# Two stages of a two-layer network: an elementwise product and a skip term change engines, and VectorE's instructions change order in attention

**Trace summary.** One profiled execution on the slowest core, in us unless ns is written; L12 is line 12 of the kernel. 1 busy time (PEld: TensorE's weight loads), 2 busy tenths in 40 slices (PEclk: granted clock), 3 DMA queues, 4 the chain that ended last, 5 costly groups with the idle time before them and its releaser, 6 DMA issues. The chain is left out here.

```text
span 3157.6 us, 58678 instructions
## 1 busy us (share of the span) xinstructions
PE 2698.2 (85%) x18432; PEld 2175.3 (69%) x18433; DVE 2070.4 (66%) x3405; ACT 1638.0 (52%) x4184; POOL 1599.8 (51%) x1473
## 2 busy tenths in 40 slices
PE   5788888888859757999989998699999999289978
PEld 1677777777847416777767777488888888278856
DVE  2798897988955557888888887344444444234455
ACT  1878887888734205888878888311111111033322
POOL 0699998999966534555555554211212121370053
PEclk7899999999979858999999998899999999599989
DMA  3122122212233511111111110321222121565477
GB/s 124 55 84 65 60 82 82 71 53 70 75 107 120 193 28 54 48 48 49 54 49 48 62 41 15 129 63 46 77 78 71 67 77 47 196 206 165 159 237 227
DMA packets 144297, 282.87 MB, mean 90 GB/s; under 512 B 19650, under 2 KB 21186, under 8 KB 143884
## 3 DMA queue, kind: packets, MB, share of 16 engines
q1 hardware_dynamic: 131764, 238.48, 23.2%
q0 software_dynamic: 12256, 40.90, 4.0%
HBM read 188.77 MB, written 90.55 MB: 88 GB/s over the span
## 5 line engine op out<-in xcount | busy, mean ns | idle before, releaser
L352 POOL TENSOR_TENSOR state_out<-state,c_row 128x512 f32<-128x512 f32 x512 | 656.9, 1317 | 68.8 <-DVE state L523 46.1
L523 DVE TENSOR_TENSOR_SCAN state<-decay,drive_ps 128x512 f32<-128x512 f32 x512 | 599.7, 1205 | 89.3 <-PE drive_ps L650 65.5
L1400 POOL TENSOR_TENSOR a_prob<-a_prob,a_inv 128x512 f32<-128x512 f32 x256 | 291.8, 1140 | 299.0 <-DVE a_inv L1597 299.0
L1473 ACT ACTIVATE a_prob<-a_prob,a_top 128x128 f32<-128x128 f32 x1024 | 397.2, 394 | 69.9 <-DVE a_top L1583 68.7
L437 ACT ACTIVATE decay<-delta,a_neg 128x512 f32<-128x512 f32 x512 | 355.3, 715 | 80.1 <-DVE state L523 79.6
L661 PE MATMUL y_ps<-ssm_ident,state_out 128*128 128x128 f32 x2048 | 318.7, 282 | 50.3 <-POOL state_out L352 40.5
L661 PEld LDWEIGHTS y_ps<-ssm_ident,state_out 128*128 128x128 f32 x2048 | 237.5, 144 | 110.0 <-POOL state_out L352 89.5
L2068 ACT CAST f_a_hi<-f_turned 128x512 fp32r<-128x512 f32 x64 | 34.5, 589 | 379.0 <-PE f_turned L2288 379.0
L431 ACT ACTIVATE u_times_b<-delta_xT,bT 128x512 f32<-128x512 f32 x320 | 228.1, 713 | 5.9 <-PE drive_ps L652 5.8
L652 PE MATMUL drive_ps<-ssm_ident,u_times_b 128*128 128x128 f32 x1280 | 202.4, 284 | 24.9 <-ACT u_times_b L431 13.3
L650 PE MATMUL drive_ps<-diag_b,delta_xT 128*128 128x128 f32 x1536 | 206.5, 278 | 7.2 <-issue 4.3
(11 more groups left out here) (362 smaller groups left out, 6765.7 us busy)
## 6 DMA issues: line engine op xcount, KB each, us to landing
c_row<-scratch_c_rows SPq DMA_DIRECT2D x128, 256.0 KB, 3.2
m_x<-scratch_sorted_h SPq DMA_DIRECT2D x72, 256.0 KB, 2.7
scratch_sorted_y<-m_y SPq DMA_DIRECT2D x72, 256.0 KB, 2.3
x_in<-in_x_rows SPq DMA_DIRECT2D x8, 1024.0 KB, 5.8
x_res<-in_x_rows SPq DMA_DIRECT2D x8, 1024.0 KB, 6.5
scratch_x<-x_res SPq DMA_DIRECT2D x8, 1024.0 KB, 5.5
b_x<-scratch_x SPq DMA_DIRECT2D x8, 1024.0 KB, 7.4
scratch_z<-b_z SPq DMA_DIRECT2D x8, 1024.0 KB, 5.2
```

Of the source, the lines that this page charges most:

```text
L352: nc.gpsimd.tensor_tensor(out_n[:, i % RING], state[:, i % RING], c_row[:, n % 4], ALU.mult).then_inc(s["out_done"], 1)
L523: nc.vector.tensor_tensor_scan(state[:, slot], decay[:, slot], drive_ps[bank_of(i)][:], 0.0, ALU.mult, ALU.add).then_inc(s["scan_done"], 1)
L1400: nc.gpsimd.tensor_tensor(prob[:, i], prob[:, i], inv[:, i].rearrange("p (a k) -> p a k", k=1).broadcast_to([P, 4, P]), ALU.mult).then_inc ...
L1473: last = nc.scalar.activation(prob[:, i, k], prob[:, i, k], ACT.Exp, scale=-1.0, bias=top[:, i, k:k + 1], accum_out=sums[:, i, k:k + 1])
```

**Timings so far.**

| what | value |
|---|---|
| median of 3 runs | 3154.42 us (3152.91 to 3155.86) |
| the profiled execution, its own time | 3159.36 us |
| span in its trace | 3157.6 us |
| TensorE busy | 2698.2 us (85%) |
| VectorE busy | 2070.4 us (66%) |
| ScalarE busy | 1638.0 us (52%) |
| GpSimd busy | 1599.8 us (51%) |
| granted clock, mean | 0.927 |
| GpSimd busy, state space, 310 to 410 us | 92.66 of 100 us |
| VectorE busy, same stretch | 89.55 of 100 us |
| VectorE busy, attention, 1600 to 1700 us | 87.04 of 100 us |

**Task.**

```python
# stage 1: x is (8, 512, 512); h is the modulated layer norm of x
dbc = einsum('bld,od->blo', x, W_in)
delta_lr, Bm, Cm = split(dbc, [64, 80])
delta = softplus(delta_lr @ W_dt.T + b_dt)
delta_A = exp(delta[..., None] * A)                      # 16 states
delta_B_x = delta[..., None] * Bm[:, :, None, :] * x[..., None]
h = scan(a2 * a1, a2 * b1 + b2)                          # along the 512 steps
y = einsum('bldn,bln->bld', h, Cm) + x * D               # x * D is the skip term
x1 = x + ga * y
...
# stage 3: block-causal attention, 32 heads of 16, blocks of 128
x2 = x1 + gb * z
g = rmsnorm(layernorm(x2) * (1 + ca) + sa)
q, k, v = rope(g @ w_q), rope(g @ w_k), g @ w_v
attn = softmax(mask(q @ k.T * scale))
r1 = h + (attn @ v) @ w_o
```

**Modification.** In the state space, VectorE's product of `gated_h` with the skip weights goes, with its buffer and its semaphore; at the start VectorE makes four diagonal matrices of those weights instead, and TensorE multiplies `gated_h` by them where it used to transpose the product. The product `u` of delta and input moves from GpSimd to VectorE, each one unit after the sum that completes delta. In attention, `ctx_low` comes two VectorE instructions later, and `centre` is split: its first instruction now stands ahead of `invert(T, t, 5)`, the rest (`modulate`) behind it.

```diff
 # state space
-    skip_out = m.sb("skip_out", [P, 2, SEQ])
+    skip_diag = m.sb("skip_diag", [P, KT, P])
...
-    NCONST = 4
+    NCONST = 4 + KT
...
 # GpSimd
-        def u_of(f, par, j):
-            pool.wait_ge(s["delta_done"], f * KT + j + 1)
-            at_least(pool, s["misc_full"], f * PIECES)
-            nc.gpsimd.tensor_tensor(u[:, j], delta[:, par, j], gated_h[:, par, j], ALU.mult).then_inc(s["u_done"], 1)
...
-                for j in range(KT):
-                    u_of(0, 0, j)
...
-                if more and i in (30, 32, 34, 36):
-                    u_of(b + 1, 1 - par, (i - 30) // 2)
...
 # ScalarE, turned_x
-                at_least(act, s["skip_done"], (f - 1) * KT)
+                at_least(act, s["skip_summed"], (f - 1) * KT)
...
 # VectorE
+        for j in range(KT):
+            nc.vector.tensor_scalar(skip_diag[:, j], ident[:], skip[:, j:j + 1], None, ALU.mult).then_inc(s["const_set"], 1)
...
+        def u_of(f, par, j):
+            dve.wait_ge(s["delta_done"], f * KT + j + 1)
+            at_least(dve, s["misc_full"], f * PIECES)
+            nc.vector.tensor_tensor(u[:, j], delta[:, par, j], gated_h[:, par, j], ALU.mult).then_inc(s["u_done"], 1)
...
-        def skip_of(b, par, j):
-            at_least(dve, s["skip_summed"], b * KT + j - 1)
-            nc.vector.tensor_scalar(skip_out[:, j % 2], gated_h[:, par, j], skip[:, j:j + 1], None,
-                                    ALU.mult).then_inc(s["skip_done"], 1)
...
+                for j in range(KT):
+                    u_of(0, 0, j)
...
-                if i in (10, 11, 18, 19):
-                    skip_of(b, par, (10, 11, 18, 19).index(i))
...
                     if i in (27, 29, 31, 33):
                         add_soft(b + 1, 1 - par, (i - 27) // 2)
+                    if i in (28, 30, 32, 34):
+                        u_of(b + 1, 1 - par, (i - 28) // 2)
...
 # TensorE
-        def sum_skip(b, j):
-            pe.wait_ge(s["skip_done"], b * KT + j + 1)
+        def sum_skip(b, par, j):
             for t in range(TT):
-                last = nc.tensor.matmul(y_ps[t][:, j * P:(j + 1) * P], skip_out[:, j % 2, t * P:(t + 1) * P], ident[:],
-                                        start=False, stop=False, is_transpose=True, skip_group_check=True)
+                last = nc.tensor.matmul(y_ps[t][:, j * P:(j + 1) * P], gated_h[:, par, j, t * P:(t + 1) * P], skip_diag[:, j],
+                                        start=False, stop=False, skip_group_check=True)
...
-                if i in (13, 14, 21, 22):
-                    sum_skip(b, (13, 14, 21, 22).index(i))
+                if i in (14, 15, 21, 23):
+                    sum_skip(b, par, (14, 15, 21, 23).index(i))
...
 # attention, VectorE
             nc.vector.scalar_tensor_tensor(out=h[:, tf], in0=x2[:, tf % 2], scalar=mv[:, 0:1], in1=rep[:, par, 1],
                                            op0=ALU.subtract, op1=ALU.mult).then_inc(s["centred"], 1)
+
+        def modulate(F, tf, par):
             dve.wait_ge(s["centred"], F + 1)
             dve.wait_ge(s["rstd_done"], F + 1)
...
                 masked(T, t, 6)
+                masked(T, t, 7)
+                least(T, t, 6)
                 if edge != 0:
                     ctx_low(T - 1)
-                masked(T, t, 7)
-                least(T, t, 6)
                 least(T, t, 7)
...
                     statistics(*ahead[:2])
+                    centre(*ahead, par ^ ((t + 3) // TT))
                 invert(T, t, 5)
                 if edge is None or edge < TILES - 3:
-                    centre(*ahead, par ^ ((t + 3) // TT))
+                    modulate(*ahead[:2], par ^ ((t + 3) // TT))
```

More of the change, by code:

```diff
@@ L234, in state_space @@
         "scaled_done", "c_stored", "c_in0", "c_in1", "c_in2", "c_in3", "diag_done", "decay_done", "drive_full", "scan_done", "out_done",
-        "skip_done", "skip_summed", "summed", "x_added")}
+        "skip_summed", "summed", "x_added")}
     block = m.ctx.enter_context(nc.Block())
@@ L1611, in _ @@
         centre(0, 0, 0, 0)
+        modulate(0, 0, 0)
         make_g(0, 0)
@@ L1615, in _ @@
         centre(1, 1, 0, 0)
+        modulate(1, 1, 0)
         g_low(0)
@@ L1623, in _ @@
         centre(2, 2, 0, 0)
+        modulate(2, 2, 0)
         def batch(b, par, last):
```

**Effect.** New time over old: 0.9961, so close to no change.

| what | before | after |
|---|---|---|
| median, us (11 runs each, same session) | 3155.49 (3152.31 to 3163.30) | 3143.37 (3140.72 to 3148.85) |
| ratio after / before | | 0.9961, 95% interval 0.9953 to 0.9969 |
| profiled execution, own time, us | 3159.36 | 3143.14 |
| span in its trace, us | 3157.6 | 3141.4 |

The kernel became 12.1 us faster, 0.39%, where 34 us were forecast. The measured time, 3143.37 us, lies just inside the forecast range (up to 3144 us), but the gain is about a third of the one forecast.

What follows compares the result with a forecast made beforehand. It took GpSimd as busiest in the state space, VectorE next, and VectorE as pacing attention. About 26 us (3.5 us a batch times 7.5) and 8 us (0.25 us a tile) made 34 us: 3120 us, range 3094 to 3144.

Steps and rivals of the forecast that it cites:

- 26 us in the state space: State space scans: 3.5 us saved a batch, times 7.5, about 26 us.
- 8 us in attention: Attention, 32 tiles: 0.25 us kept a tile by filling VectorE's wait for the rounded context, 8 us.
- GpSimd sheds 5.6 us a batch, VectorE pays 4.1.: State space: four products of delta and input leave GpSimd (4 x 1.39 us) for VectorE (4 x 1.02 us).
- Of that, 3.5 us a batch shorten the batch, with the skip term's share in it.: State space: GpSimd sheds 5.6 us and VectorE 0.9, of which 3.5 us a batch shorten the batch.
- Taking the skip products off VectorE frees 5.0 us a batch, among them one stall of 3.7 us.: State space: VectorE loses four skip products, 4 x 1.24 = 5.0 us, mostly one instruction of 3.7 us a batch.
- TensorE multiplies as many blocks as it transposed, so it costs nothing.: State space, skip term: TensorE multiplies as many blocks of the same size as it transposed before; given nothing.
- Attention: a wait of 1.4 us a tile is filled, all but 0.25 us comes back as a wait for g; this was to give 8 us.: Attention: 1.35 us of VectorE work fills its context wait; g's low part then waits; 0.25 us a tile kept.
- the premise that VectorE alone paces the tile: Attention: VectorE paces its 32 tiles of 23.5 us.
- Centring ahead of a reciprocal brings nothing.: Attention: the same work still stands between the moments and the modulation, so centring earlier gains nothing.

**Why the prediction was wrong in size.**

The direction was right, and so was the source: GpSimd's four products of delta and input. The size was not: 34 us forecast, 12.1 measured. Two terms made the 34 us: 26 us in the state space, where the scans became 9.1 us shorter, and 8 us in attention, where no gain was seen. The main cause of the measured gain is the product's move to VectorE: with that move alone the kernel took 3141.88 us, ratio 0.9948, and the scans ran 13.1 us shorter (802.5 to 789.4 us). The skip term's move alone made them 3.2 us longer (ratio 1.0010), and the new order in attention alone changed nothing that was measured (ratio 1.0000, 0.9991 to 1.0010).

1. *GpSimd sheds 5.6 us a batch, VectorE pays 4.1.* GpSimd did shed it. VectorE paid less, 4 x 0.66 = 2.6 us, as the row used for the price was itself held up (a sum of two tiles, 1.02 us on average, 0.66 when alone).

2. *Of that, 3.5 us a batch shorten the batch, with the skip term's share in it.* This is the step that failed most: the whole change gave 1.1 us a batch (102.35 to 101.25, mean of the second to seventh batch). The product's move alone gave 1.9 us (100.44), and the skip term's move took 0.8 back. VectorE already ran without a gap where the product was put: units 28 to 44 became 1.55 us longer, and only from unit 44 on, where GpSimd used to lag, did 3.32 us come back. The prediction saw that VectorE is full there, but 3.5 us a batch allowed too little for it. The relief came by way of TensorE: in 700 us of the state space its output sums waited 34.9 us for GpSimd's weighed tiles before and 3.6 us with the product on VectorE.

3. *Taking the skip products off VectorE frees 5.0 us a batch, among them one stall of 3.7 us.* The stall was real and nearly free. TensorE sets the pace there: two output sums, a drive and a block of the next batch's input projection take it 2.62 us a unit without a gap, before and after, and without the stall the scans start 2.62 us apart. With the skip term alone moved VectorE waited for TensorE instead, and units 8 to 16 fell from 15.18 to only 14.68 us. With three quarters of that projection left out, having the skip term moved was worth 0.83 us a batch in place of 0.16: TensorE's work had covered much of the stall. The last batch, which has no such projection, agrees: its units 8 to 16 took 13.14 us before and 12.01 us changed. In the whole state space the removal was worth 2.6 us, as the scans took 789.4 us with the old skip term and 786.8 us with it moved and transposed instead of multiplied. A busy VectorE (7.00 of 7 us) was taken for a limiting one; after the stall it caught up with drives that were ready.

4. *TensorE multiplies as many blocks as it transposed, so it costs nothing.* Wrong: a term was put at nothing without a reason, and the page of before could have told it. An fp32 product of a 128 x 128 block is two instructions in the trace, a transpose one: 256 records for 128 instructions, and before likewise 1536 records for the 768 drive products against 1280 for 1280 transposes. With the skip sums turned back into transposes, without their weights, the scans became 6.6 us shorter (793.4 to 786.8 us), 0.9 us a batch. That is more than the 2.6 us that VectorE's removal of the skip product brought, so the skip term's move lost time.

5. *Attention: a wait of 1.4 us a tile is filled, all but 0.25 us comes back as a wait for g; this was to give 8 us.* The new wait came as foreseen: for the context 41.7 us in 27 tiles before, 8.0 after; for g's high part none before, 25.6 after. But no gain was seen, and the premise that VectorE alone paces the tile does not hold: its waits can be removed without a change of the stage. With the wait for g removed as well, by an earlier place in ScalarE's list, attention still took 805.0 us and VectorE waited 30.2 us for TensorE's output product. So a place won on VectorE only moved its wait. TensorE, busy 600.03 of 650 us, is the likeliest pacer, but no run made its work or ScalarE's (544.51 us) shorter, and TensorE waits for GpSimd and VectorE itself; what bounds the tile stays open.

6. *Centring ahead of a reciprocal brings nothing.* The wait ahead of the modulation went from 20.9 to 18.4 us in 27 tiles; no gain is seen, as expected.

The sum as measured, in the scans: 13.1 us from the product, 3.2 us lost on the skip term, 9.9 us together where the whole change shows 9.1. The remaining 3 us of the 12.1 lie in no stage that the runs could tell from their scatter. That the time still fell inside the forecast range is no merit of the terms: both were more than twice too large, and the range was wide enough to hold them.

**What to carry to other kernels.**

Before pricing a stall as a gain, look at what the other engines do during it: if one of them works without a gap through that stretch at the pace of the loop, the stall is covered, and taking it away only moves the wait. Count the records of an instruction in the trace against those in the code before moving work onto an engine; here fp32 products counted double. And move work off a lagging engine, but not into the one stretch in which the receiving engine has no idle time: here 1.55 of 3.32 us a batch were paid back there.

**What the runs showed of the hardware.**

VectorE's fp32 skip product of 128 x 512 took 0.45 us at its shortest and 3.91 us at its longest in the kernel before; 6 of its 32 took over 3.5 us. In the kernel before, VectorE and then GpSimd in the timeline, units 10 and 11:

```profile
420.08 3.71 DVE L528 TENSOR_SCALAR skip_out<-gated_h,skip_d 128x512 f32<-128x512 f32 x1
423.71 1.20 DVE L523 TENSOR_TENSOR_SCAN state<-decay,drive_ps 128x512 f32<-128x512 f32 x1
424.84 0.45 DVE L528 TENSOR_SCALAR skip_out<-gated_h,skip_d 128x512 f32<-128x512 f32 x1
```

```profile
416.05 7.45 POOL L352 TENSOR_TENSOR state_out<-state,c_row 128x512 f32<-128x512 f32 x6
424.99 2.77 POOL L352 TENSOR_TENSOR state_out<-state,c_row 128x512 f32<-128x512 f32 x2 [1.49 <-DVE state L523]
```

The long one ends at 423.79 us, 0.3 us after GpSimd's run of six instructions (416.05 + 7.45 = 423.50 us); the short one falls into GpSimd's gap. The Trainium skill, page "SBUF — State Buffer", section "Who interferes with whom", says that `tensor_scalar` can enter a mode that takes the port pair shared with GpSimd, and that whoever comes second blocks for the whole of the other's instruction. This trace agrees in part. Of the 32 products 16 were held, and each ended 0.28 to 0.29 us after the end of a weighing: ten after the weighing that was under way (0.56 to 1.23 us in all), six after two weighings more (3.58 to 3.91 us), when GpSimd had no scanned tile left. The other 16 began in the last 0.1 us of a weighing or while GpSimd was idle, and took 0.45 to 0.46 us. No run here took GpSimd's work away from beside the product, so the mechanism is argued; the times are measured. VectorE's scan, which reads PSUM and one tile of SBUF, kept to 1.18 to 1.22 us throughout. Sums and products of two tiles, in the kernel after, took 0.66 us while GpSimd's weighings beside them took 1.64 in place of 1.27 us; one sum a batch was held instead: it began 0.18 us into a weighing (452.58 to 453.85 us) and took 1.63 us, to 454.39 us.
